# Products of single samples on four 32-column strips, and clears spread between tables

### What does this kernel compute?

```python
e = jnp.stack([tbl_f[ids[:, f]] for f in range(26)], axis=1)   # (512, 26, 128)
all_emb = jnp.concatenate([bottom[:, None, :], e], axis=1)      # (512, 27, 128)
gram = jnp.einsum('bfd,bgd->bfg', all_emb, all_emb)
z = gram[:, triu_i, triu_j]                                     # 351 pairs
h = jnp.concatenate([z, bottom], axis=1)                        # 479
h = jnp.maximum(h @ W_top1 + b_top1, 0.0)                       # 512
h = jnp.maximum(h @ W_top2 + b_top2, 0.0)                       # 256
y = h @ W_top3
```

### What was edited?

Each sample's 27 x 27 products are now one matmul, on the 32-column strip of the array that belongs to its place in a group of four. A tile's products fill two banks, and tiles take turns on the two pairs of banks, so that a product set waits for the copies of the set before the last. The clear of the five unused slots of `embT` is gone, and the clear of `pairs` is cut into four and put behind tables 4 to 7. The loads of the weights no longer wait for the one-hot tables. Of the 13 warming matmuls 4 run at the start and 9 behind the first spreading of the ids. ORDER is changed from the first product set on, and the last tile's bottom products are issued before the wait for its pair copies.

```diff
-WARM = 13
+WARM = (4, 9)
...
-PAIR = 2
-PAIR_ROWS = (PAIR - 1) * SLOT + NF
-IN_BANK = 8
+IN_BANK = 16
 BANKS = PRODUCTS // IN_BANK
...
-    q20 g0 q21 q22 g1 a00 a01 a02 a03 q23 g2 b0 a10 a11 a12 a13 c0 q30 q31 b1
-    q32 q33 g3 a20 a21 a22 a23 c1 b2 c2
+    q20 g0 g1 q21 a00 a01 a02 a03 q22 b0 a10 a11 a12 a13 c0 q23 b1 c1 g2 q30 q31 q32 a20
+    q33 a21 g3 a22 a23 z1 b2 z2 c2
...
-        pair_ps = gram_ps[:, :, 0:IN_BANK * PAIR * NF].rearrange("p b (m w) -> p b m w", w=PAIR * NF)
+        pair_ps = gram_ps[:, :, 0:IN_BANK * NF].rearrange("p b (m w) -> p b m w", w=NF)
...
-            sp.wait_ge(s_turn, turn("onehot", 0, ONEHOT - 1))
             sp.dma_start(w1p[:], w1_pairs).then_inc(s_w1, 16)
...
                 wait_turns(pe, max(last_turn(t), FIRST_FILL - 1))
-                if t == 0:
-                    pe.wait_ge(s_pad, 1)
-                else:
-                    pe.wait_ge(s_pairD, moved(DVE_SAMPLES, t))
-                    pe.wait_ge(s_pairA, moved(ACT_SAMPLES, t))
+                if t >= 2:
+                    pe.wait_ge(s_pairD, moved(DVE_SAMPLES, t - 1))
+                    pe.wait_ge(s_pairA, moved(ACT_SAMPLES, t - 1))
                 for m in range(PRODUCTS):
-                    b0 = t * P + m * PACK
-                    at = m % IN_BANK * PAIR * NF
-                    for left in (0, PAIR):
-                        two = embT[:, b0 + left:b0 + left + PAIR, :]
-                        last = nc.tensor.matmul(
-                            gram_ps[left * SLOT:left * SLOT + PAIR_ROWS, m // IN_BANK, at:at + PAIR * NF],
-                            two.rearrange("p b s -> p (b s)")[:, 0:PAIR_ROWS], two[:, :, 0:NF], start=True, stop=True)
+                    at = m % IN_BANK * NF
+                    for k in range(PACK):
+                        one = embT[:, t * P + m * PACK + k, 0:NF]
+                        last = nc.tensor.matmul(gram_ps[k * SLOT:k * SLOT + NF, t % 2 * BANKS + m // IN_BANK, at:at + NF],
+                                                one, one, start=True, stop=True)
...
             pe.wait_ge(s_zeros, 1)
-            for _ in range(WARM):
-                nc.tensor.matmul(h1_ps[:, :, :].rearrange("p n b -> p (n b)"), zeros[:, 0:P], zeros[:], start=True, stop=True)
+            fill(work_ps[:, 0], WARM[0])
...
             for k in range(AHEAD):
                 spread_ids(k)
+            fill(work_ps[:, 0], WARM[1])
             pe.wait_ge(s_ident, 1)
...
                 if step == "last_layer1":
 
+                    pe.wait_ge(s_pairD, moved(DVE_SAMPLES, TILES - 1))
+                    pe.wait_ge(s_pairA, moved(ACT_SAMPLES, TILES - 1))
+                    for n in range(N1):
+                        layer1_bottom(last1[n], t, n)
                     pe.wait_ge(s_pairD, moved(DVE_SAMPLES, TILES))
                     pe.wait_ge(s_pairA, moved(ACT_SAMPLES, TILES))
-                    for n in range(N1):
-                        layer1_bottom(last1[n], t, n)
...
-            nc.vector.memset(embT[:, :, NF:SLOT], 0.0).then_inc(s_pad, 1)
-            nc.vector.memset(pairs[:], 0.0).then_inc(s_clear, 1)
             for step, t, i in STEPS:
                 if step == "onehot" and i + 1 < ONEHOT:
                     one_hot(i + 1, 0, 1)
                     low_parts(i + 1)
                     one_hot(i + 1, 1, CHUNKS // 2)
+                    if 4 <= i < 4 + PAIR_CHUNKS:
+                        nc.vector.memset(pairs[:, i - 4, :], 0.0).then_inc(s_clear, 1)
```

More of the change, by code:

```diff
@@ L120, in plan @@
     names = {"o": "onehot", "r": "bottom", "q": "quad", "g": "gram", "a": "layer1", "b": "layer2", "c": "layer3"}
+    ends = {"z1": "last_layer1", "z2": "last_layer2"}
     for word in ORDER.split():
+        if word in ends:
+            steps.append((ends[word], LAST, 0))
+            continue
         step = names[word[0]]
         steps.append((step, 0, int(word[1:])) if step == "onehot" else (step, int(word[1]), int(word[2:] or 0)))
-    return steps + [("last_layer1", LAST, 0), ("last_layer2", LAST, 0), ("last_layer3", LAST, 0)]
+    return steps + [("last_layer3", LAST, 0)]
 STEPS = plan()
@@ L223, in build @@
         s_rowid = sem("s_rowid")
-        s_pad = sem("s_pad")
         s_clear = sem("s_clear")
@@ L425, in layer3, with fill @@
                 last.then_inc(s_ymm, 1)
+            def fill(bank, times):
+                for _ in range(times):
+                    nc.tensor.matmul(bank.rearrange("p n b -> p (n b)"), zeros[:, 0:P], zeros[:], start=True, stop=True)
             pe.wait_ge(s_zeros, 1)
-            for _ in range(WARM):
-                nc.tensor.matmul(h1_ps[:, :, :].rearrange("p n b -> p (n b)"), zeros[:, 0:P], zeros[:], start=True, stop=True)
+            fill(work_ps[:, 0], WARM[0])
             def spread_ids(k):
@@ L506, in move_pairs @@
                         eng.wait_ge(done, before + under * len(samples) + k + 1)
-                    at = s % PAIR * NF + block * COLS
-                    src = pair_ps[s * SLOT:s * SLOT + rows, :, :, at:at + cols]
+                    at = block * COLS
+                    src = pair_ps[s * SLOT:s * SLOT + rows, t % 2 * BANKS:(t % 2 + 1) * BANKS, :, at:at + cols]
                     dst = pairs[quadrant * SLOT:quadrant * SLOT + rows, 0:cols, t * P + s * PRODUCTS:t * P + (s + 1) * PRODUCTS]
@@ L558, in _ @@
                     if t == 0:
-                        dve.wait_ge(s_clear, 1)
+                        dve.wait_ge(s_clear, PAIR_CHUNKS)
                     dve.wait_ge(s_gram, t + 1)
@@ L617, in _ @@
                     if t == 0:
-                        act.wait_ge(s_clear, 1)
+                        act.wait_ge(s_clear, PAIR_CHUNKS)
                     act.wait_ge(s_gram, t + 1)
```

### What does the profiler show before the change?

The page is one execution under the profiler, slowest core; times in us unless marked ns, Lnnn a source line. Parts: engine busy times, 40 slices in busy tenths (PEclk is TensorE's granted clock), DMA queues, the critical chain, the costliest instruction groups (busy, mean ns, idle before and its releaser), DMA issues.

```text
span 124.1 us, 2519 instructions
## 1 busy us (share of the span) xinstructions
PE 101.9 (82%) x1003; PEld 84.2 (68%) x1003; DVE 72.7 (59%) x144; ACT 71.8 (58%) x161; POOL 69.0 (56%) x71
## 2 busy tenths in 40 slices
PE   6919429999999999999792299957999969937992
PEld 2308127777787787888691199947998878926990
DVE  4068899777975977995008831892583423850112
ACT  4096920479788997756508911990599513982111
POOL 3887897788887788888787878787810000000000
PEclk9999985999999999999999657999999999999999
DMA  2699977627357111114992212121200000000000
GB/s 60 174 259 239 246 168 207 194 73 209 103 155 207 45 59 40 33 42 119 349 284 62 63 42 67 44 63 48 62 22 0 0 5 5 0 0 0 5 0 1
DMA packets 5561, 11.65 MB, mean 94 GB/s; under 512 B 1994, under 2 KB 3006, under 8 KB 5422
## 3 DMA queue, kind: packets, MB, share of 16 engines
q1 hardware_dynamic: 3482, 7.28, 20.8%
q0 software_dynamic: 2048, 4.20, 12.3%
q10 hardware_dynamic: 20, 0.02, 0.1%
HBM read 11.49 MB, written 0.00 MB: 93 GB/s over the span
## 4 chain that ended last, share of the span: by engine, by line
PE 70%; DVE 18%; ACT 8%; issue 3%; DVEq 0%
PE work_ps L359 16%; PE work_ps L361 15%; PE work_ps L379 14%; DVE pairs L510 9%; PE h_ps L416 5%; PE work_ps L347 4%; ACT pairs L510 4%; PE h_ps L430 4%; PE work_ps L390 3%; PE h_ps L390 3%; PE h_ps L435 2%; DVE embT L545 2%; DVE embT L497 2%; DVE pick L527 2%; DVE pairs L546 1%
## 5 line engine op out<-in xcount | busy, mean ns | idle before, releaser
L314 POOL DMA_INDIRECT emb<-in_tbl,idx x64 | 68.1, 1065 | 20.8 <-issue 18.9
L359 PE MATMUL work_ps<-pick,hi 125*128 125x512 f32 x80 | 33.3, 417 | 5.7 <-DVE lo L532 5.7
L510 DVE COPY pairs<-work_ps 27x128 f32<-27x128 f32 (+7 forms) x80 | 22.3, 279 | 22.7 <-PE work_ps L379 20.4
L527 DVE TENSOR_SCALAR pick<-idb,rowid 125x1024 fp32r<-125x1024 f32 x40 | 28.8, 759 | 10.5 <-PE work_ps L361 6.0
L497 ACT COPY embT<-work_ps 128x512 f32<-128x512 f32 x23 | 23.7, 1114 | 15.2 <-PE work_ps L361 15.2
L361 PE MATMUL work_ps<-pick,lo 125*128 125x512 f32 x80 | 32.1, 402 | 0.0
L510 ACT COPY pairs<-work_ps 27x128 f32<-27x128 f32 (+7 forms) x80 | 20.5, 256 | 19.0 <-PE work_ps L379 17.1
L359 PEld LDWEIGHTS work_ps<-pick,hi 125*128 125x128 f32 x80 | 15.7, 196 | 10.9 <-DVE lo L532 6.3
L379 PE MATMUL work_ps<-embT 128*59 128x54 f32 x512 | 16.9, 233 | 6.8 <-DVE embT L497 3.4
L379 PEld LDWEIGHTS work_ps<-embT 128*59 128x59 f32 x512 | 16.3, 149 | 7.8 <-DVE embT L497 3.8
L361 PEld LDWEIGHTS work_ps<-pick,lo 125*128 125x128 f32 x80 | 15.6, 195 | 3.0
(11 more groups left out here) (41 smaller groups left out, 56.1 us busy)
## 6 DMA issues: line engine op xcount, KB each, us to landing
raw<-in_tbl SPq DMA_DIRECT2D x9, 448.0 KB
emb<-in_tbl,idx POOLq DMA_INDIRECT x64, 2.9
w1p<-in_w_pairs SPq DMA_DIRECT2D x1, 1024.0 KB
w2s<-in_w SPq DMA_DIRECT2D x1, 512.0 KB
raw<-in_tbl SPq DMA_DIRECT2D x9, 52.0 KB
raw<-in_tbl SPq DMA_DIRECT2D x2, 224.0 KB
bot<-in_bottom SPq DMA_DIRECT2D x1, 256.0 KB, 9.3
w1b<-in_w_bottom SPq DMA_DIRECT2D x1, 256.0 KB
```

Of the source, the lines that this page charges most:

```text
L314: pool.indirect_dma_start(emb[:, t % 2, slot - FIRST_GATHERED, :], None, tables[f], bass.IndirectOffsetOnAxis(ap=idx[:, t, f:f + 1], axis= ...
L359: nc.tensor.matmul(acc, hi[:, k % SPLITS, chunk, :], pick[:, c, half, :], start=(c + half == 0), stop=False)
L510: copy(dst.rearrange("p g (k m) -> p g k m", k=BANKS), src.rearrange("p k m g -> p g k m")).then_inc(done, 1)
L527: nc.vector.tensor_scalar(pick[:, c], idb[:, k % IDBS], rowid[:, c:c + 1], None, ALU.is_equal).then_inc(s_pick, 1)
```

### How fast was the old version?

| what | value |
|---|---|
| time of the profiled execution | 125.89 us |
| its span | 124.1 us |
| TensorE matmul busy | 101.9 us (82%) |
| VectorE busy | 72.7 us |
| ScalarE busy | 71.8 us |
| GpSimd busy | 69.0 us |
| mean granted TensorE clock | 0.959 |
| clock granted in 10 to 20, 20 to 30, 70 to 80 us | 0.89, 0.94, 0.71 |
| TensorE waited at the products for pair copies | 2.5 us, once |
| TensorE waited for the low part of a table | 5.7 us, in two waits |

### What was expected?

TensorE was taken as the limit for the first 60 us, then TensorE and pair copies in turn. 125.7 - 6.0 - 3.0 - 1.1 + 3.2 + 1.0 = 119.8; predicted 120.0 us, range 115.5 to 126.0.

### Faster or slower?

Slower: a run takes 2.6% more time than it did.

The changed kernel is slower: 129.93 us (median of 4, 128.44 to 131.1) against 125.49 us (median of 4, 125.22 to 126.19); the ratio is 1.0265 with a 95% interval of 1.0166 to 1.0364. Measured a second time, it took 129.22 us against 126.48 us, ratio 1.0221 (1.0109 to 1.0334). Both intervals lie above 1, so the change did cost time; whether it cost more than 2% they leave open. The prediction was 120.0 us. The profiled execution took 128.44 us, its span is 126.6 us. (Executions of one and the same kernel differ by a few us, and the ratios leave out those over 1.5% above the kernel's fastest.)

The account below looks back on a forecast made before the run.

Parts of the forecast that it names:

- The order: Tile product sets: second bank pair saves 2.5 us wait and 2.0 slow clock; tile 2's layer 1 returns 1.5; sum 3.0.
- The price of a pass: Product sets: 256 half-width passes at 18 ns make a set 4.5 us, 0.8 more, 3.2 us for four.
- The strongest way to the other side: Product sets: 29 ns is a cost per instruction, a set takes 7.4 us, kernel about 129 us; slower had chance 0.11.
- The front: Before the first product set: one clear dropped, one spread, 4.2 us; no return at low clock, about 1.8; sum 6.0.
- The gathers: Last quads of tiles 1 and 3: gathers keep 1.36 us each, catch the earlier front, about 1 us new waits.
- The tail: End of the kernel: the last tile's bottom products move into a wait, saving 1.1 us.

### Why was the prediction wrong?

**The main cause: TensorE ran out of instructions.** The change doubles the product instructions (1024 passes instead of 512, each a weight load and a matmul) and makes each pass much quicker. TensorE then uses up 256 instructions in 2.1 us or less, while a new block of them came every 3.5 to 3.7 us: inside the first two sets it stopped after 245 passes and then twice after 128, and went on at 60.38, 64.11 and 67.56 us. The stops, idle time of TensorE for which the profile shows no releaser, are 8.9 us in all. With only the products exchanged in the old kernel, stops of 9.6 us appeared and it took 133.78 us, ratio 1.0536 (1.0424 to 1.0647) to the old kernel. With products of two samples put back into the changed kernel the stops were gone. The second cause, 5.5 us, is a wait that the new order made (below, "The order").

The block size is read from the stops (128 passes apart, and 379 and 253 matmuls apart further on) and from the instruction queue q8 (8 packets before, 12 now, 0.20 MB). The twelve packets took 0.7% of 16 engines' span of 126.6 us, so about 1.2 us each. In the first two sets a packet started 1.1 to 1.2 us after TensorE had entered a new block (60.38 to 61.5, 64.11 to 65.3), and TensorE could go on 2.3 to 2.6 us after that. What calls for a packet wasn't tried: after the stop that ended at 92.73 us the next one came only at 100.8 us, when TensorE had got past its wait for copies.

The Trainium skill, in "Runtime: NRT & Kernel Launch", section "Instruction fetch mechanics", gives the same block: 16 KiB, 256 instructions. It says too that the cost of crossing a block is "mostly hidden"; here the trace disagrees, with 8.9 us.

**The price of a pass.** The prediction took 18 ns for a pass and 4.5 us for a set, 0.8 more than before, 3.2 us for all four. The passes themselves were better than forecast: in the first two sets about 15 ns (128 in 2.07 us, the last one's own 0.2 us taken off), in the two last ones about 8.5 ns (230 in 2.15 us, 197 in 1.84). But the sets took 12.7 us for the first two together, 5.2 and 4.8 us for the others: 22.7 us in place of the forecast 18, and of the 17.2 us of the old kernel's sets. The step that failed was to price a set as passes times spacing, with nothing that bounds how fast instructions arrive. Without the 8.9 us of stops the four sets took 13.8 us, less than the 17.2 us before: it was the instructions' arrival that turned a gain into a loss.

**The strongest way to the other side** was put at 7.4 us for a set and 129 us in the end. The time came out so, but not by that mechanism, so the agreement is luck: no cost of 29 ns per instruction exists here. The old spacing belonged to the 59 by 54 product on two strips.

**The front.** The prediction took 6.0 us off the front by dropping one clear and spreading the other. The first product set starts at 55.24 instead of 61.44 us, 6.2 us sooner, and the clock stays at 1.00 in the stretch from 10 to 30 us, where it was 0.89 and 0.94. This step held. (The size varies with the execution: the changed kernel's second profile has the first set at 57.31 us.)

**The order.** The prediction had 4.5 us gained by the second pair of banks and 1.5 us given back by layer 1 of tile 2. The old wait for pair copies (2.5 us) did go. But the new order put the last quads behind the third set, and there one wait took 5.5 us: TensorE needs a transposition bank, the bank is emptied by ScalarE, and ScalarE first makes its 20 pair copies (93.14 to 98.72 us) and then the copy of the quad (to 99.80 us). The step that failed here: the prediction looked at the wait of layer 1 for these copies, and not at the quads' own copies in the same queue. The granted clock was 0.54 from 93.2 to 99.8 us, during that wait, and 0.80 from there to 110 us. Eight layer-1 passes took 1.71 us where they take 0.89 at full clock. With the four last quads ahead of the third set the wait was gone, and the fastest execution took 121.99 us (median 124.35).

**The sum of the two losses.** From the first set's start to the end it took 62.7 us before the change, and 71.3 and 70.2 us in the two profiles of the changed kernel. With products of two samples it was 67.6, with the quads ahead 65.8, with both 63.0. So the two losses together explain the growth. How they share it is less sure: the single repairs' profiles are not of their fastest executions, and by the fastest times the repairs give 5.2, 6.7 and together 8.2 us (from 128.7 us to 123.48, 121.99 and 120.55), by the medians 2.3, 4.9 and 7.8 us. The fastest execution with either single repair is below the old kernel's (125.5 us); by the medians products of two samples, 126.96 us, are no clear gain on 127.26.

That both repairs end near the 120 us forecast is luck too. They have the old products, so the forecast's 3.2 us for the new ones is not in them, and with both TensorE still waits 2.9 us for the last gather, at 87.2 to 90.1 us, and 5.2 us for pair copies in front of layer 1. Behind the first set's start they are no quicker than the old kernel (63.0 against 62.7 us): their gain is the front's, and the 3.0 us forecast for the banks and the order never showed.

**The gathers.** The prediction put 1.0 us of new waits for them. TensorE waited 0.8 us for gathers in all, where it was 2.6 us before: the stops and the wait for copies gave them time.

**The tail.** From the fourth set's end to the end it is 3.0 us less than before, where 1.1 was forecast for the bottom products. This doesn't confirm the forecast: two layer-1 steps that stood in this stretch before now stand ahead of the fourth set.

### What carries over to other kernels?

Before work is cut into more and smaller TensorE instructions, count instructions per microsecond as well as columns: here 256 of them (128 matmuls with their weight loads) could be had every 3.5 to 4.0 us for as long as a burst lasted, and bursts of 512 passes used them in 2.1 us. The old products, 256 instructions in 3.7 us, were just slow enough: they lost 0.3 us in one stop. Stops that the profile puts down to "issue", at equal distances in the count of instructions, are the sign. When buffers are doubled and steps reordered, follow each copy engine's own queue through the new order: a short copy that frees a bank can stand behind twenty others.

### What did the runs show of the hardware?

- Passes of 27 stationary and 27 moving columns on four strips, each with its own weight load, run about 8.5 ns apart at a granted clock of 1.00 (230 in 2.15 us, 197 in 1.84, in the third and fourth set). In the first two sets they ran 15 ns apart (128 in 2.07 us); the trace shows short gaps there, of up to 0.28 us. GpSimd's gathers were running then and no longer in the two last sets; whether they are the reason wasn't tried.
- With 54 moving columns, also at 1.00, it was 13.4 and 11.9 ns in the third and fourth set (230 in 3.31 us, 197 in 2.56). On two strips, 59 by 54 columns, 256 passes took 7.14 us, 28 ns each.
- The spacing depends on the granted clock where nothing else slows the passes: with the last quads moved ahead, 128 passes took 1.71 us at 0.50, about 12 ns each, against 8.5 at 1.00. A set of the products of two samples took 3.70 us at full clock and 5.67 us at a mean of 0.62.
- The Trainium skill, in "TensorE: Matmul & The Clock Gate", section "Back-to-back issue gap", states a floor of about 25 ns for moving widths of 1 to 64 columns, for matmuls taken by themselves. The 8.5 ns measured here for a weight load and a matmul on four strips lie below it.
- The interval between blocks of instructions was 3.73 and 3.45 us in the changed kernel, 3.45 and 4.00 when it was run again, and 4.00 and 3.46 with twice the columns at a clock of 1.00. In these rows it follows neither the clock nor the width of the products.
- In every profile with products of single samples the first stop of a burst came after 245 passes (490 instructions) at the latest.
